# A graph layer with residual norm: z turned by SBUF transfers and VectorE instead of TensorE transposes

### What is the reference?

```python
loop = arange(n); src = concat([src, loop]); dst = concat([dst, loop])
deg = segment_sum(ones, dst, n)
norm = rsqrt(deg)[src] * rsqrt(deg)[dst]
h = x @ W                                   # 768 x 768, float32
out = segment_sum(h[src] * norm[:, None], dst, n) + b
x = layernorm(x + out)                      # over the 768 features
```

### What does the change do?

The transposes on TensorE (and the function `turn` there) are gone. After z is made, SyncE issues four transfers within SBUF. Number q takes columns 192 q to 192 q + 191 of all 128 rows of z and puts them on partitions 32 q to 32 q + 31, four rows side by side on each (partition j holds rows 4 j to 4 j + 3), in packets of 768 bytes. One VectorE instruction then transposes all blocks of 32 by 32 into the PSUM tile where TensorE put the turned z before. W's rows are loaded in the order that fits, in four transfers. z is made one tile earlier than before, the scan runs 9 instead of 8 windows ahead, and the gather 12 instead of 11. The products are all 384 columns wide, and one VectorE pass over PSUM, not two, takes their sum. The low part of W is computed after five scans, not before the first.

```diff
-SCAN_AHEAD = 8
-GATHER_AHEAD = 11
+SCAN_AHEAD = 9
+GATHER_AHEAD = 12
+BLOCK = 32
+    PARTS = P // BLOCK
+    PIECE = D // PARTS
-        w_parts = sb("w_parts", [P, KC, 2, D], F32R)
+        w_parts = sb("w_parts", [P, 2, KC, D], F32R)
+        pieces_t = sb("pieces_t", [P, 2, D], F32)
...
-            sp.dma_start(w_raw[:, :, :], w.rearrange("(c p) n -> p c n", p=P)).then_inc(w_in, 16)
+            for q in range(PARTS):
+                sp.dma_start(w_raw[q * BLOCK:(q + 1) * BLOCK, :, :],
+                             w[q * PIECE:(q + 1) * PIECE, :].rearrange("(c i) n -> i c n", i=BLOCK)).then_inc(w_in, 16)
...
+            def spread_pieces(t):
+                k = t.slot(2)
+                sp.wait_ge(z_ready, t.n + 1)
+                for q in range(PARTS):
+                    sp.dma_start(pieces_t[q * BLOCK:(q + 1) * BLOCK, k, :].rearrange("j (s c) -> j s c", s=PARTS),
+                                 z_t[:, k, q * PIECE:(q + 1) * PIECE]).then_inc(pieces_in[k], 16)
+
             def step(t):
+                if (t + 2).exists(TILES):
+                    spread_pieces(t + 2)
+                if (t + 4 - XR).exists(TILES) and (t + 4).exists(TILES):
+                    load_x(t + 4)
                 if (t + SCAN_AHEAD).exists(WINDOWS):
                     store_sums(t + SCAN_AHEAD)
-                if (t + 4 - XR).exists(TILES) and (t + 4).exists(TILES):
-                    load_x(t + 4)
...
-            dve.wait_ge(w_hi_ready, 1)
-            dve.tensor_tensor(w_lo, w_raw[:, :, :], w_hi.bitcast(F32), ALU.subtract).then_inc(w_split, 1)
...
+            def turn(t):
+                k = t.slot(2)
+                dve.wait_ge(pieces_in[k], 16 * PARTS * (t.round(2) + 1))
+                at_least(dve, zl_ready, (t - 2).n + 1)
+                dve.transpose(z_flat[k].rearrange("p (c j s) -> p s c j", c=KC, s=PARTS),
+                              pieces_t[:, k, :].rearrange("p (s c j) -> p s c j", s=PARTS, c=KC)).then_inc(zt_ready, 1)
...
-                product = o_ps[t.slot(2)][:, :, :].rearrange("p a b -> p (a b)")
-                dve.scalar_tensor_tensor(out=y_t[:, k, :], in0=product[:, 0:D], scalar=inverse[:, bass.ds(t.n, 1)],
-                                         in1=x_t[:, t.slot(XR), :], op0=ALU.mult, op1=ALU.add).then_inc(y_ready, 1)
+                dve.scalar_tensor_tensor(out=halves(y_t[:, k, :]), in0=o_ps[t.slot(2)][:, :, 0:HALF],
+                                         scalar=inverse[:, bass.ds(t.n, 1)], in1=halves(x_t[:, t.slot(XR), :]),
+                                         op0=ALU.mult, op1=ALU.add).then_inc(y_ready, 1)
                 dve.wait_ge(y_ready, t.n + 1)
-                dve.scalar_tensor_tensor(out=y_t[:, k, WIDE:D], in0=product[:, D:D + REST],
-                                         scalar=inverse[:, bass.ds(t.n, 1)], in1=y_t[:, k, WIDE:D],
-                                         op0=ALU.mult, op1=ALU.add).then_inc(rest_ready, 1)
...
                 if t.exists(TILES):
                     z_low(t)
+                if (t + 2).exists(TILES):
+                    make_z(t + 2)
                 if (t + 1).exists(TILES):
-                    make_z(t + 1)
+                    turn(t + 1)
...
+            for k in range(5):
+                scan(Tile(0, k))
+            dve.wait_ge(w_hi_ready, 1)
+            dve.tensor_tensor(w_lo, w_raw[:, :, :], w_hi.bitcast(F32), ALU.subtract).then_inc(w_split, 1)
+            scan(Tile(0, 5))
+            make_z(Tile(0, 0))
+            for k in range(6, 8):
+                scan(Tile(0, k))
+            turn(Tile(0, 0))
+            make_z(Tile(0, 1))
+            scan(Tile(0, 8))
...
-            def turn(t):
-                pe.wait_ge(z_ready, t.n + 1)
-                at_least(pe, zl_ready, (t - 2).n + 1)
-                for c in range(KC):
-                    ins = nc.tensor.transpose(z_flat[t.slot(2)][:, c * P:(c + 1) * P],
-                                              z_t[:, t.slot(2), c * P:(c + 1) * P], ident[:, :])
-                ins.then_inc(zt_ready, 1)
...
                 for c in range(KC):
                     for part in (w_hi, w_lo):
-                        nc.tensor.matmul(wide, zh_t[:, k, c, :], part[:, c, 0:WIDE],
-                                         start=(c == 0 and part is w_hi), stop=False)
-                    nc.tensor.matmul(both, zh_t[:, k, c, :], w_parts[:, c, :, WIDE:D], start=(c == 0), stop=False)
+                        for h in range(2):
+                            nc.tensor.matmul(o_ps[k][:, h, 0:HALF], zh_t[:, k, c, :],
+                                             part[:, c, h * HALF:(h + 1) * HALF],
+                                             start=(c == 0 and part is w_hi), stop=False)
                 pe.wait_ge(zl_ready, t.n + 1)
                 for c in range(KC):
-                    nc.tensor.matmul(wide, zl_t[:, k, c, :], w_hi[:, c, 0:WIDE], start=False, stop=(c == KC - 1))
-                    ins = nc.tensor.matmul(rest, zl_t[:, k, c, :], w_hi[:, c, WIDE:D], start=False, stop=(c == KC - 1))
+                    for h in range(2):
+                        ins = nc.tensor.matmul(o_ps[k][:, h, 0:HALF], zl_t[:, k, c, :],
+                                               w_hi[:, c, h * HALF:(h + 1) * HALF], start=False, stop=(c == KC - 1))
```

More of the change, by code:

```diff
@@ L76, in gnn_kernel @@
     HALF = D // 2
-    WIDE = 512
-    REST = D - WIDE
+    PARTS = P // BLOCK
+    PIECE = D // PARTS
     TILES = -(-NODES // P)
@@ L105, in gnn_kernel @@
         XR, HR, AR, GR, YR, OR = 6, 6, 3, 3, 3, 3
-        w_parts = sb("w_parts", [P, KC, 2, D], F32R)
-        w_hi, w_lo = w_parts[:, :, 0, :], w_parts[:, :, 1, :]
+        w_parts = sb("w_parts", [P, 2, KC, D], F32R)
+        w_hi, w_lo = w_parts[:, 0, :, :], w_parts[:, 1, :, :]
         yo_t = sb("yo_t", [P, YR + OR, D], F32)
@@ L202, in gnn_kernel @@
         c_rows_t, c_sum = z_t[0:EP, 0, :], z_t[0:EP, 1, :]
[L203 to L206, removed]
+        c_spread_t, c_same_t = pieces_t[0:EP, 0, 0:P], pieces_t[0:EP, 0, P:P + EP]
+        c_earlier, c_below = pieces_t[0:EP, 0, 2 * P:2 * P + EP], pieces_t[0:EP, 0, 3 * P:3 * P + EP]
         z_ps = [pb(f"z_ps{k}", [P, 2, 512]) for k in range(2)]
@@ L241, in gnn_kernel @@
         z_ready, zt_ready, zh_ready, zl_ready = sem("z_ready"), sem("zt_ready"), sem("zh_ready"), sem("zl_ready")
-        rest_ready = sem("rest_ready")
+        pieces_in = [sem(f"pieces_in{k}") for k in range(2)]
         product_ready, y_ready, yb_ready = sem("product_ready"), sem("y_ready"), sem("yb_ready")
@@ L328, in _ @@
                     sp.dma_start(node_sums[bass.ds(r * P, P), :], zeros[:, :]).then_inc(sums_zeroed, 16)
+            def spread_pieces(t):
[4 more added lines that the diff above has]
+                                 z_t[:, k, q * PIECE:(q + 1) * PIECE]).then_inc(pieces_in[k], 16)
             def step(t):
+                if (t + 2).exists(TILES):
+                    spread_pieces(t + 2)
+                if (t + 4 - XR).exists(TILES) and (t + 4).exists(TILES):
+                    load_x(t + 4)
                 if (t + SCAN_AHEAD).exists(WINDOWS):
                     store_sums(t + SCAN_AHEAD)
-                if (t + 4 - XR).exists(TILES) and (t + 4).exists(TILES):
-                    load_x(t + 4)
-            for k in range(SCAN_AHEAD):
+            for k in range(6):
                 store_sums(Tile(0, k))
-            steps(sp, step, TILES - 5)
+            spread_pieces(Tile(0, 0))
+            for k in range(6, 8):
+                store_sums(Tile(0, k))
+            spread_pieces(Tile(0, 1))
+            store_sums(Tile(0, 8))
+            steps(sp, step, TILES - 3)
         @block.gpsimd
@@ L450, in gather_all @@
             def gather_all(taken):
-                for k in range(HR, SCAN_AHEAD):
+                for k in range(HR, HR + 2):
                     gather_edges(Tile(0, k))
@@ L454, in gather_all @@
                 pool.sem_inc(paced, 1)
-                for k in range(GATHER_AHEAD - SCAN_AHEAD):
-                    gather_sums(Tile(0, k), taken)
-                    gather_edges(Tile(0, SCAN_AHEAD + k))
+                gather_sums(Tile(0, 0), taken)
+                gather_edges(Tile(0, HR + 2))
+                gather_sums(Tile(0, 1), taken)
+                for k in range(HR + 3, GATHER_AHEAD - 1):
+                    gather_edges(Tile(0, k))
+                gather_sums(Tile(0, 2), taken)
+                gather_edges(Tile(0, GATHER_AHEAD - 1))
                 def step(t):
@@ L495, in _ @@
             nc.scalar.activation(degree[:, :], hist_ps, ACT.Copy, bias=1.0).then_inc(degree_ready, 1)
-            act.wait_ge(w_in, 16)
+            act.wait_ge(w_in, 16 * PARTS)
             nc.scalar.copy(w_hi, w_raw[:, :, :]).then_inc(w_hi_ready, 1)
@@ L697, in chunk @@
                 then(dve.tensor_copy(c_dst[:, :], edge_sb[:, bass.ds(c, 1), 1]))
-                dve.tensor_scalar(c_spread_t[:, :], ones[0:EP, 0:P], c_dst[:, 0:1], None, ALU.mult
```

(60 more changed lines are left out.)

### What did one profiled run look like?

How to read it: one execution, slowest core, us unless ns; L and a number is a source line. 1 busy time by engine, 2 the same in 40 slices (tenths; PEclk the granted TensorE clock), 3 DMA queues, 4 the chain that set the end, 5 groups by cost and what they waited for, 6 DMA issues and landing times.

```text
span 2844.7 us, 50489 instructions
## 1 busy us (share of the span) xinstructions
PE 2784.6 (98%) x14286; PEld 2319.6 (82%) x14286; DVE 2114.2 (74%) x4032; ACT 1427.8 (50%) x2418; POOL 1093.0 (38%) x1197
## 2 busy tenths in 40 slices
PE   7599999999999999999999999999999999999998
PEld 2488888888888888888888888888888888888887
DVE  8677777777777787777777777766666666666665
ACT  9355555555555555555555555544444444444444
POOL 4655545555555555455545555311111111111110
PEclk9799999999999999999999999999999999999999
DMA  5577777777777777777666666644444444444443
GB/s 173 164 244 253 247 247 246 250 249 247 249 251 246 249 246 246 248 247 236 225 207 194 191 193 193 190 134 138 139 132 133 137 138 136 134 132 135 135 135 98
DMA packets 213903, 553.81 MB, mean 195 GB/s; under 512 B 49692, under 2 KB 49945, under 8 KB 213842
## 3 DMA queue, kind: packets, MB, share of 16 engines
q1 hardware_dynamic: 96786, 261.60, 27.9%
q0 software_dynamic: 60096, 138.08, 17.7%
q10 hardware_dynamic: 56976, 153.63, 14.4%
HBM read 411.76 MB, written 254.67 MB: 234 GB/s over the span
## 4 chain that ended last, share of the span: by engine, by line
PE 97%; DVE 1%; DMA 1%; issue 1%; POOL 0%; ACT 0%; DVEq 0%; ACTq 0%; POOLq 0%
PE o_ps L866 39%; PE o_ps L871 19%; PE o_ps L868 19%; PE o_ps L872 10%; PE z_ps L855 9%; PE z_ps L824 1%; DMA chunk_sb<-in_edges_dram,chunk_at 0%; DMA window_sums<-a_t 0%; DVE w_parts L736 0%; DMA g_t<-window_sums,sum_ring 0%; DVE a_t L743 0%; DVE hot_tile L587 0%; DVE guess L658 0%; POOL lim L353 0%; ACT yo_t L525 0%
## 5 line engine op out<-in xcount | busy, mean ns | idle before, releaser
L866 PE MATMUL o_ps<-w_parts,zh_t 128*128 128x512 f32 x4692 | 1511.8, 403 | 0.1
L508 ACT CAST zh_t<-z_ps 128x768 fp32r<-128x768 f32 x391 | 312.9, 800 | 1363.7 <-PE z_ps L855 1363.7
L866 PEld LDWEIGHTS o_ps<-w_parts,zh_t 128*128 128x128 f32 x4692 | 852.9, 188 | 171.9 <-issue 0.3
L868 PE MATMUL o_ps<-w_parts,zh_t 128*128 128x512 f32 x2346 | 922.5, 393 | 0.0
L411 POOL DMA_INDIRECT g_t<-window_sums,sum_ring x391 | 421.2, 1077 | 1209.1 <-DMA window_sums<-a_t 612.0
L758 DVE TENSOR_TENSOR zl_t<-z_ps,zh_t 128x768 fp32r<-128x768 f32 x391 | 374.3, 957 | 633.5 <-ACT zh_t L508 633.5
L871 PE MATMUL o_ps<-w_parts,zl_t 128*128 128x512 f32 x2346 | 842.2, 395 | 0.0
L872 PE MATMUL o_ps<-w_parts,zl_t 128*128 128x256 f32 x2346 | 657.1, 280 | 0.0
L868 PEld LDWEIGHTS o_ps<-w_parts,zh_t 128*128 128x128 f32 x2346 | 440.5, 188 | 114.2
L871 PEld LDWEIGHTS o_ps<-w_parts,zl_t 128*128 128x128 f32 x2346 | 440.1, 188 | 106.0
L872 PEld LDWEIGHTS o_ps<-w_parts,zl_t 128*128 128x128 f32 x2346 | 441.8, 188 | 17.5
(11 more groups left out here) (101 smaller groups left out, 886.7 us busy)
## 6 DMA issues: line engine op xcount, KB each, us to landing
x_t<-in_x_dram SPq DMA_DIRECT2D x343, 384.0 KB
out_dram<-yo_t ACTq DMA_DIRECT2D x343, 384.0 KB
window_sums<-a_t SPq DMA_DIRECT2D x256, 384.0 KB, 3.2
x_t<-in_x_dram SPq DMA_DIRECT2D x48, 336.0 KB
out_dram<-yo_t ACTq DMA_DIRECT2D x48, 336.0 KB
g_t<-window_sums,sum_ring POOLq DMA_INDIRECT x391
h_t<-in_x_dram,source_ring POOLq DMA_INDIRECT x256
h_w<-source_weight,source_ring POOLq DMA_INDIRECT x256
```

Of the source, the lines that this page charges most:

```text
L866: nc.tensor.matmul(wide, zh_t[:, k, c, :], part[:, c, 0:WIDE], start=(c == 0 and part is w_hi), stop=False)
L868: nc.tensor.matmul(both, zh_t[:, k, c, :], w_parts[:, c, :, WIDE:D], start=(c == 0), stop=False)
```

### What were the times without the change?

| what | value |
|---|---|
| time, median of 3 runs | 2846.77 us (2846.67 to 2847.3) |
| the profiled execution: its own time, and its span | 2846.5 us, 2844.7 us |
| TensorE matmuls, busy | 2784.6 us (98%), 14286 of them |
| TensorE weight loads, busy | 2319.6 us (82%) |
| VectorE, busy | 2114.2 us (74%) |
| ScalarE, busy | 1427.8 us (50%) |
| GpSimd, busy | 1093.0 us (38%) |
| mean granted clock of TensorE | 0.991 of full speed |
| DMA | 553.81 MB in 213903 packets, mean 195 GB/s |

### Did it help?

Change in run time: +5.9%.

The changed kernel takes 3017.91 us (median of 4 runs, 3005.96 to 3018.63) against 2847.03 us: a ratio of 1.0589 with a 95% interval of 1.0563 to 1.0616. It is slower by 6%.

The account below looks back on a forecast made before the run. TensorE was taken to set the end, at 6.96 us a tile: 2847 us less 227 us of transposes gives 2620, and about 40 us of DMA delays made the forecast 2660 us, range 2600 to 2800 us.

Parts of the forecast that it names:

- TensorE is freed of 0.58 us a tile, and the products keep their time: TensorE: dropping six transposes saves 0.58 us a tile, 227 us in 391 tiles; products of 384 still take 6.38 us.
- VectorE's turn costs what other passes cost: VectorE: the added pass over 768 elements a row costs like the subtraction from PSUM, 0.96 us.
- VectorE has about 6.0 us of work in 6.38, tight but below: VectorE: 5.5 us a tile, less a 0.48 us piece, plus the turning pass, stays below TensorE's 6.38 us.
- DMA comes near saturation and costs 0.17 us a tile, 40 us together: DMA, first 250 tiles: 512 added packets, 20 to 31 engine-us on 80, near saturation; about 0.17 us a tile, 40 us.
- A late piece, one of the four transfers, would hold VectorE's turn: VectorE's turn, first 250 tiles: a piece landing late under DMA load holds it, about 0.17 us a tile, 40 us.
- The rival with a time near 2880 us: VectorE: turn's PSUM writes take 2 us or more, pieces queue; over 7.2 us for 250 tiles; slower overall had 0.11.

### Why was the prediction wrong?

**The main cause.** The edge sums go round a loop: VectorE scans a window, SyncE stores it to HBM, GpSimd gathers it as g, VectorE makes z from g, and in the same fixed order reaches the scan that the tile two steps later needs. The loop has two tiles' time. In the kernel before it needed some 6.6 to 6.8 us a tile, hidden under TensorE's 6.96: with 0.69 us of TensorE's work left out and nothing else changed, a tile came down only to 6.81 and 6.57 us while there were windows, and to 6.27 after them. The change lengthened the loop, and a tile took 8.05 us. Three things in it grew. The transfers keep the store and the gathers in flight for longer (the store landed in 5.6 us instead of 3.4). From the start of z to the start of the scan VectorE takes 3.73 us instead of 3.38, as the turn of 0.99 us came in and a pass of 0.48 us went out. And GpSimd's copy of source indices, which waits for a scan, now waits for the same scan as the gather of g behind it, on every third tile, with two other gathers between them. The proof that it is this loop is that distance alone repairs it. With the scan one tile further ahead and nothing else changed, all transfers and the turn kept, the kernel took 2651.73 us instead of 3017.91, 6.44 us a tile from 1000 to 1500 us.

**TensorE is freed of 0.58 us a tile, and the products keep their time:** right in the sum, where nothing else limits. After the windows a tile takes 6.36 us, and 6.38 was forecast. Two small errors cancel in it. With the transposes put back on TensorE and no transfers, six of them take 0.65 us of the chain, not 0.58, and a tile takes 7.01 us instead of 6.96, which the narrower products account for.

**VectorE's turn costs what other passes cost:** right, 0.99 us with its scattered writes into PSUM. The Trainium skill, "VectorE: DVE Perf Modes", section "The three transpose paths", says that VectorE transposes only blocks of 32 by 32, each by itself, and that a full 128 by 128 is TensorE's or the DMA's. This kernel is built that way: the trace has one VectorE transpose of 128x768 a tile, after four transfers have dealt z out.

**VectorE has about 6.0 us of work in 6.38, tight but below:** right as far as it goes (364.6 us busy in 500, 5.9 us for each of its 62 tiles; with the scan further ahead the same engine kept up with 6.44 us a tile). But the prediction compared each engine's busy time with the period, and it did not follow the loop, whose time is in flight: of 16.55 us for two tiles in one stretch of the chain, 5.68 are one gather.

**DMA comes near saturation and costs 0.17 us a tile, 40 us together:** this is the step that failed. In the changed kernel the term was 1.69 us a tile at mid-run (8.05 less 6.36), ten times as much. The load itself was sized right: after the windows there are 29 engine-us a tile more (0.76 x 16 x 6.36 against 0.43 x 16 x 6.96), where 20 to 31 was estimated. What the load does was wrong. At a busy share of 0.86 the engines were not the limit; the transfers lengthen a loop that had almost no slack, and for this loop the prediction had no term. Transfers that nobody read, added to a kernel with the turn on TensorE, cost 177 us (3052.5 against 2875.3), of which a part is SyncE's time to issue them. And the load is not all: with three quarters of the transfers left out, the changed kernel still took 2852.12 us, 7.40 us a tile. Where the loop had one tile more, the term came out near its forecast: 6.51 us a tile from 500 to 1000 us is 0.15 above 6.36, and from 120 to 1500 us the kernel lost about 40 us. The forecast of 2660 us was thus near what the change gives with that distance (2651.73 us), and not what it gives as it stands. The term's working was loose all the same: 80 engine-us and up to 31 more are 111, which over 16 engines are 6.9 us a tile, not 6.55.

**A late piece, one of the four transfers, would hold VectorE's turn:** wrong for this kernel. VectorE waited 18 us of 500 ahead of the turn and 103 us ahead of z. It became right when the loop had its extra tile: then VectorE waited 44 us of 500 for the pieces (500 to 1000 us) and not at all for g.

**The rival with a time near 2880 us** named a slow turn and pieces stuck in a queue, at over 7.2 us a tile. (By the prediction's own terms, 7.2 us in 250 tiles gives near 2825 us; 2880 needs 7.4.) The side was right and the mechanism was not: neither the turn nor the pieces were waited for long.

The Trainium skill, "DMA: Bandwidth & Descriptors", section "Anatomy of one DMA — SWDGE (gpsimd) path", says of transfers issued by GpSimd that the semaphore fires only when the last byte is confirmed as landed, and that this is slowest where the target is HBM. The gathers of this loop are issued by GpSimd and write SBUF; one of g landed in 4.3 us (median) in the changed kernel. The store is issued by SyncE and writes HBM; it rose from 3.4 to 5.6 us under load. How much of either is confirmation and how much queueing no run here separates.

Nor do the runs split what the turn in the loop and GpSimd's order cost each on their own at full load. With the scan 10 tiles ahead, leaving the gather of rows at 12 instead of 13 was worth 186 us (2838.22 to 2651.73); with the scan 9 ahead it was not tried, and there the store, with its 5.6 us, ran nearly as late as the copy and the two gathers.

TensorE's granted clock was 0.94 from 1000 to 1500 us, where it had been 1.00. It is a consequence: TensorE was idle for 72 of 500 us there, and its products with the high part of z took 361 ns on average, against 339 ns after the windows. Both went away with the longer distance (clock 1.00, 3 us idle, 340 ns).

### What carries over to other kernels?

Before work is taken off the busiest engine, look for the loops that go through memory and back in a fixed number of tiles, and compare their whole time, transfers in flight included, with that number of periods; here neither the busy shares nor a wait of 3 us in 500 showed how close the loop was. Leaving out a little of the busiest engine's work in the unchanged kernel measures that slack in one run. If a change adds transfers, give the loop another tile of distance, and check every queue in the engines' order that waits for the same producer, since moving all distances by one (scan and gather together) keeps the second wait.

### What did the runs show of the hardware?

- A DMA busy share of 0.86 was no limit. With the scan further ahead, shares of 1.00 and 1.03 with 315 and 326 GB/s were reached; as a share above 1 cannot be a part of a capacity, the figure does not say how full the engines are. The work itself cost about the same: from 500 to 1000 us 0.84 x 16 x 8.15 = 109 engine-us a tile in the changed kernel, 1.03 x 16 x 6.51 = 107 with the scan further ahead, for 2.1 MB a tile in both.
- A packet of the transfers within SBUF (768 bytes) costs about 44 ns of an engine. After the windows SyncE's queue took 0.206 x 16 x 6.96 = 22.9 engine-us and 149 packets a tile before, and 0.473 x 16 x 6.36 = 48.1 engine-us and 725 packets a tile in the changed kernel. A 3 KB packet to HBM took 116 ns, for four times the bytes:

```profile
q1 hardware_dynamic: 12846, 33.72, 20.6%
q1 hardware_dynamic: 56985, 61.94, 47.3%
```

- SyncE needs 2.5 to 2.7 us to issue the four transfers of a tile, against 0.35 us for one store of 384 KB:

```profile
1206.76 2.50 SPq L337 DMA_DIRECT2D pieces_t<-z_t  x4
1209.53 0.37 SPq L295 DMA_DIRECT2D x_t<-in_x_dram  x1
1210.63 0.35 SPq L300 DMA_DIRECT2D window_sums<-a_t  x1
```
